# A tuned four-layer transformer kernel on one core: the chains between attention units cut by query tile

## The chip, the cores and the metric

One core of one Trainium2 chip runs the whole program in one launch. The metric is the device time of that launch in microseconds (us); lower is better. A profile of one execution comes with it: its span, and every instruction of TensorE (PE), VectorE (DVE), ScalarE (ACT), GpSimd (POOL) and of SyncE's DMA queue (SP).

## The reference

Two batches (b = 0, 1) of 256 tokens with 128 features pass through four layers, which hold six attentions with 8 or 16 heads. The names of the kernel for them are SA0, CA0 (self and cross attention and a gated feed-forward), CA1 (cross attention and a 256-step scan), SA2, CA2 (self and cross attention and a feed-forward) and CA3 (cross attention, output norm). Only the last three matter here:

```python
# L2: _attn for SA2 (self, triangle mask after the softmax), then for CA2 (keys from the context)
qk = jnp.einsum('bhqd,bhkd->bhqk', q, k)            # 16 heads of 8
a = jax.nn.softmax(qk, axis=-1)                     # SA2: times triu
z = jnp.einsum('bhqk,bhkd->bhqd', a, v)
z = z.reshape(b, s, h * dh)                         # _merge_buggy: NO transpose of heads and tokens
return _ln(resid + z, g, be)
# after CA2: y = relu(x @ w1 + b1) @ w2 + b2; x = _ln(y + x)
# L3 (CA3): q_norm = rmsnorm(x), attention over 512 context rows, out @ Wo, rmsnorm(x + out)
```

The reshape without a transpose has a consequence that the change uses: token rows 0 to 127 of z come from heads 0 to 7 of all 256 queries, and rows 128 to 255 from heads 8 to 15. SA2 has 256 keys, CA2 and CA3 have 512.

## The kernel before

**Units, groups, steps.** Each attention of each batch is a unit, u = 0 to 11, run in order; this text writes CA2.0 for u = 8 (CA2, batch 0) and CA2.1 for u = 9. A unit of 16 heads has four groups g0 to g3 of 4 heads. For a group the kernel does, in this order:

- `scores` (L836): queries against keys, into one of three PSUM banks called `ring`, 8 tiles a group with 512 keys (4 with 256); DVE takes the row maximum of each (`rowmax`, L1259). These scores serve the maximum alone.
- `shift`: DVE makes minus the maximum in two bf16 parts (`shift_p`, L1267 and L1269), PE turns it (L853; for the first group of a unit L849), ACT copies it, and for all but a unit's first group SP moves it into two rows of `q_pack` by a DMA (L784). For the first group of a unit ACT writes `q_pack` itself (L1103).
- `step` (L872): the transposed scores of 128 keys, with the shift inside, into one of two PSUM tiles `st_ps`; ACT takes the exponential of all 1024 columns (`probs_e`, L1092). There are 4 steps a group with 512 keys, 2 with 256. In SA2 POOL multiplies by the triangle (L1511).
- `values` (L909; L898, L901 and L905 in SA2): probabilities times values into `o_ps`, one for each step; `drain` (ACT, L1098), then `finish` (PE L948, DVE L1278 and L1281) writes the four heads of `attn`.

**The chain.** Between a unit and the next unit of the same batch stands a chain of small operations, `chain(u)`. For SA2 it is: `zstore` (SP, L791: `attn` to DRAM), `zload` (SP, L797: back into `z` in the merged layout), `zadd` (DVE, L1299), `stats` (DVE, L1317 to L1330), `pow` (POOL, L1478), `norm` (DVE, L1340), `nT` (PE L819, ACT L1117), `tok` (POOL), `qproj` (PE L988, DVE L1368 and L1369), `qsplit` (DVE L1376 to L1383: three bf16 parts) and `qload` (SP, L732: six DMAs into `q_pack` of the next unit). For CA2 there are three norms (a, b, c), with `relu`, `ffout` and `tokd` between them. All of it works on both query tiles (256 tokens) at once, and starts when the last group of the unit is finished.

**The context of CA3.** For each batch `cnorm` (POOL), `cT` (PE L976, ACT), `kproj` (PE L988, ACT twice), `vproj` (PE L999, ACT), `krest` and `ksplit` (POOL, ACT) and `kload` (SP L771 and L777, seven DMAs) make keys and values of CA3.

**What sets the order.** `schedule()` is a list scheduler that runs when the program is built. It has engine costs for each item (`parts`), must-come-before pairs (`needs`), and picks the item with the least ready time, minus a bonus for its kind (`FIRST`, `CHAIN_FIRST` 0.51, `EXTRA_FIRST` -0.45 for the context items). `AHEAD = 3` lets scores run at most three groups ahead of the group that is being finished. The result, `SCHED`, is one list, and every engine walks it in that order and does its part of each item. Engines meet through semaphores alone, so an instruction that waits holds up everything behind it on its own engine.

Of the kernel before, what the change touches and what calls it, by code (L numbers as in the profile page):

```python
# [30 lines left out]
ALU = mybir.AluOpType  # L31
# [11 lines left out]
PARTS = 3  # L43
# [105 lines left out]
def chain(u):  # L149

    layer = UNITS[u][0]
    norm = lambda tag: [("stats", u, tag), ("pow", u, tag), ("norm", u, tag)]
    nxt = u + 2
    query = [("qproj", nxt), ("qsplit", nxt), ("qload", nxt)]
# [8 lines left out]
    if layer == SA2:  # L163
        return [("zstore", u), ("zload", u), ("zadd", u)] + norm("a") + [("nT", u, "a"), ("tok", u, "a")] + query
    if layer == CA2:
        return ([("zstore", u), ("zload", u), ("zadd", u)] + norm("a") + [("nT", u, "a"), ("tok", u, "a"), ("relu", u), ("ffout", u)]
                + norm("b") + [("tokd", u, "b")] + norm("c") + [("nT", u, "c")] + query)
# [13 lines left out]
def parts(item):  # L181
# [6 lines left out]
    if kind == "values":  # L188
        if UNITS[GROUPS[STEPS[item[1]][0]][0]][0] == SA2:
            return [("PE", 0.9)]  # L190
        return [("PE", 0.73)]
    wide = 2 if len(item) > 1 and kind in ("kproj", "ksplit", "vproj") and KEYS[UNITS[item[1]][0]] == S2 else 1
# [23 lines left out]
def needs():  # L216
# [34 lines left out]
    for u, (layer, b) in enumerate(UNITS):  # L251
        c = [x for x in chain(u) if x[0] != "tok"]
# [10 lines left out]
        for x in chain(u):  # L263
            if x[0] == "tok":
                line([x], ("norm", u, "a"))
                line([("ffout", u)] if layer in (CA0, CA2) else [("zadd" if layer == SA2 else "oproj", u + 2)], x)
# [33 lines left out]
    line([("kload", 11)], ("maskprep",), last_values(7))  # L300
# [12 lines left out]
    line([("relu", 9)], ("ffout", 8))  # L313
# [118 lines left out]
_n = [0] * B  # L432
for _i in SCHED:
    if _i[0] in IN_CHAIN:
        _b = UNITS[_i[1]][1]
        _n[_b] += 1
        CHAIN[_i] = _n[_b]
# [21 lines left out]
def build_program(nc, x_tok, x_t, ctx_tok, ctx_t, probs, mask, w, cols, rows, toks, ident, dist, slopes, tri, ones, out):  # L459
    with ExitStack() as stack:  # L460
# [104 lines left out]
        chain_s = [sem(f"chain{b}") for b in range(B)]  # L565
        q_parts = [sem(f"q_parts{b}") for b in range(B)]
# [5 lines left out]
        z_stored = {u: sem(f"z_stored{u}") for u in z_dram}  # L572
        z_landed = {u: sem(f"z_landed{u}") for u in z_dram}
# [100 lines left out]

        def chained(e, key):
            e.wait_ge(chain_s[UNITS[key[1]][1]], CHAIN[key])

        def source_ready(e, u):
# [4 lines left out]
            elif layer == SA2:  # L683
                taken(e, ("xT", b))
            else:
                taken(e, ("nT", u - 2, {CA0: "a", CA1: "c", CA2: "a", CA3: "c"}[layer]))
# [20 lines left out]
        def _(sp):  # L707
# [4 lines left out]
            for item in SCHED:  # L712
# [6 lines left out]
                elif kind == "qload":  # L719
# [8 lines left out]
                    for n in range(TERMS):  # L728

                        if n == 0 or Q_TERM[n] != Q_TERM[n - 1]:  # L730
                            sp.wait_ge(q_parts[b], PARTS * layer + Q_TERM[n] + 1)
# [53 lines left out]
                elif kind == "zstore":  # L785

                    u = item[1]
                    b = UNITS[u][1]
                    taken(sp, ("finish", GROUP_AT[(u, 3)]))
                    for qt in range(QT):  # L790
                        sp.dma_start(z_dram[u][:, qt * 128:(qt + 1) * 128, :].rearrange("h s d -> s h d"),  # L791
                                     attn[b][:, qt, :].rearrange("p (h d) -> p h d", d=8)).then_inc(z_stored[u], 16)
                elif kind == "zload":
                    u = item[1]
                    b = UNITS[u][1]
                    sp.wait_ge(z_stored[u], 32)
                    sp.dma_start(z[b][:, :, :], z_dram[u].rearrange("(t h) (a r) d -> (h a) t (r d)", t=QT, r=16)).then_inc(z_landed[u], 16)  # L797
# [9 lines left out]
        def _(pe):  # L807
            pe.wait_ge(consts_set, 2)

            def bias_rows(dst, name, n):  # L810

                for i in range(n):
                    pe.matmul(dst[:, i * 128:(i + 1) * 128], ones_row[:, :], row_sb[:, ROW[name], :], start=(i == 0), stop=False, skip_group_check=True)  # L813

            def turn(key, src):

                dst = claim(pe, key)
                for qt in range(QT):
# [114 lines left out]
            for item in SCHED:  # L933
# [20 lines left out]
                elif kind == "oproj":  # L954
# [4 lines left out]
                    if layer != CA3:  # L959
                        bias_rows(dst, f"bo{layer}", QT)  # L960
# [5 lines left out]
                elif kind == "nT":  # L966
                    chained(pe, ("norm", item[1], item[2]))
# [10 lines left out]
                elif kind in ("qproj", "kproj"):  # L978
                    u = item[1]
                    layer, b = UNITS[u]  # L980
                    if kind == "qproj":
                        source_ready(pe, u)
                        src = query_source(u)
# [4 lines left out]
                    nc.tensor.matmul(dst[:, 0:src.shape[1]], W(f"{kind[0]}{layer}"), src, start=True, stop=True).then_inc(full(item), 1)  # L988
                elif kind == "vproj":
# [5 lines left out]
                    if layer != CA3:  # L995
                        bias_rows(dst, f"bv{layer}", KEYS[layer] // 128)
# [14 lines left out]
                elif kind == "relu":  # L1011
                    u = item[1]
                    taken(pe, ("nT", u, "a"))
                    dst = claim(pe, item)
                    nc.tensor.matmul(dst[:, 0:T], W("f1"), XT[UNITS[u][1]][:, :], start=True, stop=True).then_inc(full(item), 1)
                elif kind == "ffout":
# [59 lines left out]
        def _(act):  # L1076
# [7 lines left out]
            for item in SCHED:  # L1084
# [27 lines left out]
                elif kind == "nT":  # L1112
# [4 lines left out]
                    nc.scalar.activation(XT[b][:, :], src[:, 0:T], ACT.Identity, scale=C(g), bias=C(bias) if bias else 0.0).then_inc(free(item), 1)  # L1117
# [100 lines left out]
        def _(dve):  # L1218
# [414 lines left out]
```

## Time and profile before

| | us |
|---|---|
| median of 3 runs | 631.65 (629.17 to 707.47) |
| the profiled execution's own time | 627.04 |
| its span, first to last instruction | 625.2 |
| busy in the span: PE / DVE / ACT / POOL | 531.3 / 307.8 / 266.2 / 123.9 |
| mean granted TensorE clock, share of full speed | 0.929 |

A timeline row reads: start, duration, engine, line, operation, output<-inputs, shape, count, and in brackets how long the engine had been idle before and what ended that. A windows row gives the busy time of each engine in a stretch, then the granted PE clock as a share of 2.4 GHz (0.50 is 1.2 GHz). "SPq" is the issue of DMAs by SP.

### The profile page before, as it was taken

The page shows a single profiled execution, that of the slowest core. Times are in us where ns is not written, and L with a number is a line of the kernel's source. Part 1 is how long each engine was busy: PE and PEld are TensorE (multiplying, and loading weights), DVE is VectorE, ACT ScalarE, POOL GpSimd, SP SyncE. Part 2 cuts the span into 40 slices and gives each one's busy share as a digit, 9 for nine tenths or more (in the row PEclk, how much of TensorE's full clock was granted, in tenths as well). Part 3 has the DMA queues.
Part 4 walks back from the last instruction along what each step waited for, and adds up shares of the span by engine and source line. Part 5 has one row for each costly group of instructions (what it writes and reads, how often), then busy time and mean ns, then how long its engine had stood idle before and what let it go on. Part 6 is the DMA issues. An engine that isn't in the chain of part 4 may idle for free.

```text
span 625.2 us, 10254 instructions
## 1 busy us (share of the span) xinstructions
PE 531.3 (85%) x3840; PEld 278.2 (44%) x3856; DVE 307.8 (49%) x810; ACT 266.2 (43%) x578; POOL 123.9 (20%) x123
## 2 busy tenths in 40 slices
PE   4899888999898777999999999759878899499884
PEld 3565543346355333555555556425424334144332
DVE  4746489966376522000000001736567894587772
ACT  1246546564634362333333331335605557046553
POOL 9314501011110108800000000125721001010000
PEclk9999999999968798999999997769969999679997
DMA  5711310000220200000000000320141010200000
GB/s 139 305 49 41 80 53 25 2 3 2 77 51 8 69 2 1 1 1 0 1 2 0 1 1 3 95 59 3 18 84 21 17 19 2 42 2 22 6 10 10
DMA packets 41482, 20.77 MB, mean 33 GB/s; under 512 B 19464, under 2 KB 40521, under 8 KB 41290
## 3 DMA queue, kind: packets, MB, share of 16 engines
q1 hardware_dynamic: 38560, 15.43, 10.2%
q10 hardware_dynamic: 2872, 4.68, 2.1%
q8 instruction: 31, 0.51, 0.3%
q14 instruction: 19, 0.16, 0.1%
HBM read 6.54 MB, written 0.79 MB: 12 GB/s over the span
## 4 chain that ended last, share of the span: by engine, by line
PE 53%; DVE 22%; issue 7%; DMA 7%; ACT 5%; SPq 4%; POOL 1%; DVEq 0%; ACTq 0%; POOLq 0%
PE st_ps L917 13%; DVE rowmax L1259 13%; PE st_ps L929 9%; PE st_ps L872 7%; PE ring L836 5%; PE o_ps L909 5%; SPq L732 3%; DMA q_pack<-qp 2%; PE ring L813 2%; ACT probs_e L1092 2%; PE ring L988 2%; DMA q_pack<-shift_t 2%; PE ring L999 1%; PE ring L819 1%; DMA z_scratch<-attn 1%
## 5 line engine op out<-in xcount | busy, mean ns | idle before, releaser
L1259 DVE TENSOR_REDUCE rowmax<-ring 128x1 f32<-128x512 f32 (+1 forms) x288 | 183.5, 684 | 39.5 <-PE ring L836 29.6
L1092 ACT ACTIVATE probs_e<-st_ps 128x1024 f32<-128x1024 f32 x144 | 144.8, 1024 | 96.2 <-PE st_ps L872 80.2
L917 PE MATMUL st_ps<-dist_sb,idb_sb 128*128 128x512 bf16 x252 | 97.7, 394 | 0.1
L836 PE MATMUL ring<-k_odd,q_pack 96*128 96x256 bf16 (+1 forms) x224 | 67.2, 360 | 23.4 <-DMA q_pack<-qp 6.5
L1205 ACT ACTIVATE w_sb<-st_ps 64x2 f32<-64x2 f32 x255 | 42.2, 165 | 92.1 <-PE st_ps L929 92.1
L929 PEld LDWEIGHTS st_ps<-w_sb 64*64 64x64 f32 x508 | 47.7, 131 | 59.2 <-ACT w_sb L1205 59.2
L929 PE MATMUL st_ps<-w_sb 64*64 64x2 f32 x508 | 69.4, 204 | 4.2 <-ACT w_sb L1205 4.2
L1439 DVE TENSOR_TENSOR w_sb<-w_sb 64x512 f32<-64x512 f32 x1 | 0.7, 684 | 135.4 <-ACT w_sb L1205 135.4
L1478 POOL TENSOR_TENSOR rs<-ve,half 128x2 f32<-128x2 f32 x20 | 14.1, 706 | 261.8 <-DVE ve L1330 196.9
L872 PE MATMUL st_ps<-q_pack,k_odd 128*128 128x256 bf16 x320 | 56.9, 294 | 7.7 <-DMA q_pack<-shift_t 5.4
L836 PE MATMUL ring<-k_even,q_pack 96*128 96x512 bf16 x128 | 48.3, 407 | 6.8 <-DMA q_pack<-qp 3.7
L836 PEld LDWEIGHTS ring<-k_odd,q_pack 96*128 96x128 bf16 x224 | 21.1, 103 | 55.1 <-DVE rowmax L1259 22.6
L872 PEld LDWEIGHTS st_ps<-q_pack,k_odd 128*128 128x128 bf16 x320 | 30.4, 104 | 30.8 <-issue 9.6
L1495 POOL TENSOR_TENSOR kf<-kf,kp 128x512 f32<-128x512 f32 x8 | 9.3, 1159 | 175.0 <-ACT kf L1140 174.7
L909 PE MATMUL o_ps<-probs_e,v_even 128*16 128x256 f32 x512 | 39.4, 384 | 0.3
L872 PE MATMUL st_ps<-q_pack,k_even 128*128 128x256 bf16 x256 | 39.0, 278 | 0.3 <-ACT probs_e L1092 0.2
L1278 DVE RECIPROCAL rden<-ring 128x8 f32<-128x8 f32 x44 | 9.0, 204 | 60.2 <-PE ring L948 60.1
L872 PEld LDWEIGHTS st_ps<-q_pack,k_even 128*128 128x128 bf16 x256 | 22.4, 99 | 19.2 <-issue 10.4
L909 PE MATMUL o_ps<-probs_e,v_odd 128*16 128x256 f32 (+1 forms) x384 | 28.9, 385 | 0.6
L917 PEld LDWEIGHTS st_ps<-dist_sb,idb_sb 128*128 128x128 bf16 x268 | 25.9, 97 | 5.8 <-issue 0.9
L1103 ACT ACTIVATE q_pack<-ring 2x1024 bf16<-2x1024 bf16 x8 | 8.1, 1012 | 43.3 <-PE ring L849 43.3
L836 PEld LDWEIGHTS ring<-k_even,q_pack 96*128 96x128 bf16 x128 | 11.7, 98 | 31.7 <-DVE rowmax L1259 17.7
(186 smaller groups left out, 636.1 us busy)
## 6 DMA issues: line engine op xcount, KB each, us to landing
q_pack<-qp SPq DMA_DIRECT2D x72, 64.0 KB, 2.0
k_even<-kp SPq DMA_DIRECT2D x24, 128.0 KB
k_odd<-kp SPq DMA_DIRECT2D x24, 128.0 KB, 2.4
w_sb<-in_w ACTq DMA_DIRECT2D x1, 2048.0 KB
k_odd<-kp SPq DMA_DIRECT2D x18, 64.0 KB
tok_sb<-in_toks ACTq DMA_DIRECT2D x1, 832.0 KB, 7.7
q_pack<-shift_t SPq DMA_DIRECT2D x36, 4.0 KB
ctxT_sb<-in_ctx_t SPq DMA_DIRECT2D x1, 512.0 KB, 5.8
```

Source lines behind the costliest of these rows:

```text
L732: sp.dma_start(q_term(u, n)[:, 0:HEADS[layer] * T].rearrange("p (h t) -> p h t", t=T), qp[b][:, Q_TERM[n], :]).then_inc(q_landed[u], 16)
L813: pe.matmul(dst[:, i * 128:(i + 1) * 128], ones_row[:, :], row_sb[:, ROW[name], :], start=(i == 0), stop=False, skip_group_check=True)
L836: last = nc.tensor.matmul(to, q_rows(u, 0, rows_n)[:, h * T + qt * 128:h * T + (qt + 1) * 128], k_rows(u, 0, rows_n)[:, h * n_keys:(h + 1) ...
L872: last = nc.tensor.matmul(to, k_rows(u, 0, rows_n)[:, h * n_keys + kt * 128:h * n_keys + (kt + 1) * 128], q_rows(u, 0, rows_n)[:, h * T:(h ...
L909: last = nc.tensor.matmul(o_ps[32 * j:32 * j + wide, 0:T], v[:, kt, heads_of(gi)[j], :], e[:, j * T:(j + 1) * T], start=(kt == 0), stop=(k ...
L917: nc.tensor.matmul(st_ps[1][:, 0:512], idb_sb[:, :], dist_sb[:, :, :].rearrange("p t k -> p (t k)"), start=True, stop=True)
L929: nc.tensor.matmul(scan_ps[:, (t - 1) * B:t * B], W("at", S_STATE), G[:, t - 1, :], start=False, stop=(t == T - 1), skip_group_check=True) ...
L988: nc.tensor.matmul(dst[:, 0:src.shape[1]], W(f"{kind[0]}{layer}"), src, start=True, stop=True).then_inc(full(item), 1)
L1092: nc.scalar.activation(probs_e[n % 3][:, :], st_ps[n % 2][:, :], ACT.Exp, scale=exp_scale(STEPS[n][0])).then_inc(exp_done, 1)
L1205: nc.scalar.activation(G[:, t, :], scan_ps[:, (t - 1) * B:t * B], ACT.Silu).then_inc(scan_g, 1)
L1259: nc.vector.tensor_reduce(rowmax[gi % 2][:, qt, j0:j0 + n], src[:, :].rearrange("p (h k) -> p h k", h=n), AX_X, ALU.max)\
L1478: nc.gpsimd.tensor_tensor(rs[b][:, :], ve[b][:, :], half[:, 0:QT], ALU.pow).then_inc(chain_s[b], 1)
```

## The change

Each item of the chains of SA2 and CA2 gets a last index t = 0 or 1, the query tile, and is done for 128 tokens. `zstore`, `zload` and the rest of tile 0 need heads 0 to 7 alone, and so wait for group g1 of the unit, not for g3. Each tile has its own semaphores. Only `qload` stays whole and waits for both tiles.

```diff
+    if layer == SA2:
+        return [("zstore", u, t), ("zload", u, t), ("zadd", u, t)] + norm("a") + [("nT", u, "a", t), ("tok", u, "a", t)] + query
...
     for u, (layer, b) in enumerate(UNITS):
+        if layer in (SA2, CA2):
+            for t in range(QT):
+                line([x for x in chain(u, t) if x[0] != "tok"], ("finish", GROUP_AT[(u, 2 * t + 1)]))
...
-    line([("kload", 11)], ("maskprep",), last_values(7))
+    line([("kload", 11)], ("maskprep",), last_values(7), ("zload", 7, 1))
+    line([("cnorm", 11)], ("step", STEP_AT[(GROUP_AT[(8, 0)], 2)]))
+    line([("cT", 11), ("step", STEP_AT[(GROUP_AT[(8, 2)], 0)])])
+    line([("ksplit", 11), ("step", STEP_AT[(GROUP_AT[(8, 3)], 3)])])
+    for u in (7, 9):
+        line([("qload", u + 1), ("zstore", u, 1)])
+        line([("zadd", u, 1)], ("shift", GROUP_AT[(u + 1, 0)]))
...
-                    taken(sp, ("finish", GROUP_AT[(u, 3)]))
+                    taken(sp, ("finish", GROUP_AT[(u, 2 * t + 1)]))
                     for qt in range(QT):
-                        sp.dma_start(z_dram[u][:, qt * 128:(qt + 1) * 128, :].rearrange("h s d -> s h d"),
-                                     attn[b][:, qt, :].rearrange("p (h d) -> p h d", d=8)).then_inc(z_stored[u], 16)
+                        sp.dma_start(z_dram[u][8 * t:8 * (t + 1), qt * 128:(qt + 1) * 128, :].rearrange("h s d -> s h d"),
+                                     attn[b][:, qt, t * 64:(t + 1) * 64].rearrange("p (h d) -> p h d", d=8)).then_inc(z_stored[(u, t)], 16)
...
-                    sp.dma_start(z[b][:, :, :], z_dram[u].rearrange("(t h) (a r) d -> (h a) t (r d)", t=QT, r=16)).then_inc(z_landed[u], 16)
+                    sp.dma_start(z[b][:, t, :], z_dram[u][8 * t:8 * (t + 1)].rearrange("h (a r) d -> (h a) (r d)", r=16)).then_inc(z_landed[(u, t)], 16)
```

In these lines 7 is SA2.1, 8 CA2.0, 9 CA2.1 and 11 CA3.1. The pair of `cT` of CA3.1 and the first step of CA2.0's g2 says that `cT` comes before that step. The order of the program up to the first `zstore` of SA2.0 is the same in both kernels. Three places show what moved.

PE, from the end of CA2.0's g1 to the first steps of g2. Line 948 (after the change 1000) is the turn of `finish`, 836 (888) a score tile, 853 (905) the shift, 872 (924) a step, 909 (961) values. Before:

```order
L948 MATMUL ring<-id_sb,o_sb 128x128 x2
L836 MATMUL ring<-k_even,q_pack 128x512 x2
L872 MATMUL st_ps<-q_pack,k_even 128x256 x8
L836 MATMUL ring<-k_even,q_pack 128x512 x2
L872 MATMUL st_ps<-q_pack,k_even 128x256 x4
L836 MATMUL ring<-k_even,q_pack 128x512
L853 MATMUL ring<-idb_sb,shift_p 8x128 x2
```

After:

```order
L1000 MATMUL ring<-id_sb,o_sb 128x128 x2
L905 MATMUL ring<-idb_sb,shift_p 8x128 x2
L888 MATMUL ring<-k_even,q_pack 128x512 x10
L905 MATMUL ring<-idb_sb,shift_p 8x128 x2
L888 MATMUL ring<-k_even,q_pack 128x512 x6
L1028 MATMUL ring<-id_sb,cn 128x128 x4
L905 MATMUL ring<-idb_sb,shift_p 8x128 x2
L871 MATMUL ring<-id_sb,nrm 128x128
L924 MATMUL st_ps<-q_pack,k_even 128x256 x8
```

Between the finish of g1 and the first step of g2 stood two score tiles; now there stand the 16 tiles of CA2.1's g0 and g1, the turned context (L1028) and a norm of tile 0 (L871).

SP, from the first store of SA2 on. 791 (843) is `zstore`, 797 (849) `zload`, 732 (784) `qload`, 771 and 777 (823 and 829) `kload`, 784 (836) a shift. Before:

```order
L791 DMA z_scratch<-attn 128x16x8 x2
L784 DMA q_pack<-shift_t 2x4x256
L797 DMA z<-z_scratch 128x2x128
L732 DMA q_pack<-qp 8x16x256 x6
L771 DMA k_odd<-kp 8x16x512 x6
L777 DMA k_odd<-w_sb 1x16x512
L791 DMA z_scratch<-attn 128x16x8 x2
L797 DMA z<-z_scratch 128x2x128
```

After, from the store of SA2.0's tile 1 on:

```order
L843 DMA z_scratch<-attn 128x8x8 x2
L836 DMA q_pack<-shift_t 2x4x256
L849 DMA z<-z_scratch 128x128
L843 DMA z_scratch<-attn 128x8x8 x2
L849 DMA z<-z_scratch 128x128
L784 DMA q_pack<-qp 8x16x256 x6
L843 DMA z_scratch<-attn 128x8x8 x2
L849 DMA z<-z_scratch 128x128
```

The seven key DMAs of CA3.1 no longer stand between the queries of CA2.0 and the store of SA2.1; they now stand after the two shifts of CA2.1's g0 and g1.

PE, from the last steps of CA2.1 to the first scores of CA3.0. 819 (871) turns a norm, 988 (1041) is the query projection. Before:

```order
L909 MATMUL o_ps<-probs_e,v_even 16x256 x12
L948 MATMUL ring<-id_sb,o_sb 128x128 x2
L819 MATMUL ring<-id_sb,nrm 128x128 x2
L988 MATMUL ring<-XT,w_sb 128x256
L836 MATMUL ring<-k_odd,q_pack 128x512 x10
```

After:

```order
L1041 MATMUL ring<-XT,w_sb 128x128
L961 MATMUL o_ps<-probs_e,v_even 16x256 x8
L871 MATMUL ring<-id_sb,nrm 128x128
L1000 MATMUL ring<-id_sb,o_sb 128x128 x2
L1068 MATMUL ring<-XT,w_sb 128x128
L865 MATMUL ring<-row_sb,ones_row 128x128
L1079 MATMUL ring<-w_sb,hT 128x128
L888 MATMUL ring<-k_odd,q_pack 128x512 x10
```

The query projection of CA3.0 stood behind the last values of CA2.1; now its second half stands ahead of the last two of them, and the turn, relu and feed-forward of CA2.1's tile 0 stand ahead of CA3.0's scores.

## Rows read from the trace of the kernel before

**Rows 1.** The page, part 1: busy us, share of span, instructions.
```profile
PE 531.3 (85%) x3840; PEld 278.2 (44%) x3856; DVE 307.8 (49%) x810; ACT 266.2 (43%) x578; POOL 123.9 (20%) x123
```

**Rows 2.** Windows: stretch, length, busy PE, PEld, DVE, ACT, POOL, PEclk, DMA share, GB/s.
```profile
461.30:503.70 42.40, 37.11 (x252) 15.17 (x252) 35.91 (x81) 19.40 (x25) 2.16 (x3) 0.88 0.17 35
503.70:531.90 28.20, 26.50 (x249) 11.45 (x248) 18.33 (x58) 19.21 (x27) 3.20 (x5) 1.00 0.09 11
531.90:541.30 9.40, 1.75 (x7) 0.83 (x8) 2.88 (x10) 0.81 (x2) 0.38 (x1) 0.75 0.41 71
541.30:572.50 31.20, 28.24 (x172) 11.48 (x170) 27.05 (x72) 14.21 (x19) 3.56 (x5) 0.80 0.00 1
...
485.00:501.00 16.00, 13.51 (x102) 5.53 (x98) 14.24 (x34) 8.60 (x13) 0.00 (x0) 1.00 0.05 14
```

**Rows 3.** Timeline of DVE at the starts of units.
```profile
461.77 4.88 DVE L1259 TENSOR_REDUCE rowmax<-ring 128x1 f32<-128x512 f32 x8 [2.41 <-PE ring L836]
...
473.11 0.43 DVE L1299 TENSOR_TENSOR r<-z,X 128x256 f32<-128x256 f32 x1 [2.27 <-DMA z<-z_scratch]
...
477.83 0.60 DVE L1340 TENSOR_SCALAR nrm<-r,mv,rs 128x128 f32<-128x128 f32 x2
...
541.75 1.89 DVE L1259 TENSOR_REDUCE rowmax<-ring 128x1 f32<-128x512 f32 x3 [5.05 <-PE ring L836]
```

**Rows 4.** The chain that ended last, in order of time.
```profile
452.71 0.45 PE ring L819 x2
...
454.64 0.48 DVE qp L1368
...
535.14 0.66 SPq L732
...
538.52 2.53 DMA q_pack<-qp
```

**Rows 5.** Timeline of PE: CA3.1's context, then values, a step and a finish.
```profile
442.79 0.60 PE L976 MATMUL ring<-id_sb,cn 128*128 128x128 f32 x4
...
444.54 1.02 PE L988 MATMUL ring<-cT,w_sb 128*128 128x512 f32 x2
...
445.40 1.05 PE L999 MATMUL ring<-w_sb,cT 128*128 128x128 f32 x8
...
573.37 0.62 PE L909 MATMUL o_ps<-probs_e,v_odd 128*16 128x256 f32 x8
573.93 0.61 PE L872 MATMUL st_ps<-q_pack,k_odd 128*128 128x256 bf16 x4
...
583.71 0.41 PE L948 MATMUL ring<-id_sb,o_sb 128*128 128x128 f32 x2 [0.27 <-ACT o_sb L1098]
```

**Rows 6.** Timeline of ACT: four steps with nothing else to wait for.
```profile
576.86 3.85 ACT L1092 ACTIVATE probs_e<-st_ps 128x1024 f32<-128x1024 f32 x4
```

**Rows 7.** Timeline of SP's queue.
```profile
455.15 4.41 SPq L732 DMA_DIRECT2D q_pack<-qp  x6
459.74 3.89 SPq L771 DMA_DIRECT2D k_odd<-kp  x6
463.68 0.58 SPq L777 DMA_DIRECT2D k_odd<-w_sb  x1
464.30 3.50 SPq L791 DMA_DIRECT2D z_scratch<-attn  x2
...
509.47 1.34 SPq L791 DMA_DIRECT2D z_scratch<-attn  x2
```

**Rows 8.** Windows in which PE has little but score tiles.
```profile
209.00:211.00 2.00, 0.78 (x2) 0.19 (x2) 1.97 (x6) 0.47 (x1) 1.42 (x2) 1.00 0.00 0
211.00:213.00 2.00, 0.78 (x3) 0.23 (x3) 2.00 (x6) 0.00 (x0) 0.43 (x1) 0.85 0.07 13
213.00:215.00 2.00, 1.35 (x6) 0.62 (x7) 1.76 (x5) 0.56 (x1) 0.00 (x0) 0.50 0.48 140
...
464.00:467.00 3.00, 2.71 (x5) 0.42 (x4) 2.80 (x6) 0.00 (x0) 0.00 (x0) 0.50 0.76 134
```

More of the change, by code:

```diff
@@ L146, in tiles, with halved, span, columns @@
     return [(qt, j, n) for qt in range(QT) for j in range(0, 4, n)]
-def chain(u):
+WHOLE = {"stats": 3, "pow": 3, "norm": 3, "nT": 3, "tok": 3, "tokd": 3, "zstore": 2, "zload": 2, "zadd": 2, "relu": 2, "ffout": 2, "qproj": 2, "qsplit": 2,
+         "attnT": 2, "oproj": 2, "outmul": 2}
+def halved(item):
+    return len(item) > WHOLE[item[0]]
+def span(item):
+    return (item[-1],) if halved(item) else tuple(range(QT))
+def columns(item):
+    return slice(item[-1] * 128, (item[-1] + 1) * 128) if halved(item) else slice(0, T)
+def rest(item):
+    return item[WHOLE[item[0]]:]
+def chain(u, t=None):
     layer = UNITS[u][0]
-    norm = lambda tag: [("stats", u, tag), ("pow", u, tag), ("norm", u, tag)]
+    end = () if t is None else (t,)
+    norm = lambda tag: [("stats", u, tag, *end), ("pow", u, tag, *end), ("norm", u, tag, *end)]
     nxt = u + 2
-    query = [("qproj", nxt), ("qsplit", nxt), ("qload", nxt)]
+    query = [("qproj", nxt, *end), ("qsplit", nxt, *end), ("qload", nxt)]
     if layer == SA0:
@@ L265, in needs @@
                 line([x], ("norm", u, "a"))
[L266 removed]
+                line([("ffout", u)] if layer == CA0 else [("oproj", u + 2)], x)
     for u in (0, 1):
@@ L312, in needs @@
         line([("glu", 3, f)], ("ffout", 2))
-    line([("relu", 9)], ("ffout", 8))
+    for t in range(QT):
+        line([("relu", 9, t)], ("ffout", 8, t))
     line([("win", 4)], ("ffout", 3))
@@ L673, in loaded, with chain_sem, query_parts, source_ready @@
                 e.wait_ge(in_rest, 80)
+        def chain_sem(key):
+            return chain_s[UNITS[key[1]][1]][span(key)[0]]
         def chained(e, key):
-            e.wait_ge(chain_s[UNITS[key[1]][1]], CHAIN[key])
-        def source_ready(e, u):
+            e.wait_ge(chain_sem(key), CHAIN[key])
+        def query_parts(u):
+            layer, b = UNITS[u]
+            return [(q_parts[b][t], PARTS * (layer if t == 0 else layer - CA2)) for t in range(QT if layer >= CA2 else 1)]
+        def source_ready(e, u, end=()):
             layer, b = UNITS[u]
```

171 lines of the change are left out of this document (93 added, 78 removed).

## The prediction

> **What bounds the kernel now.** I read the page first. PE is busy 85% of the span, DVE 49% [rows 1], so no engine is full everywhere and the stages have to be read one by one. The order of the program is the same in both kernels up to the first store of SA2.0; what comes before stays as it is. For the rest I took windows between marks that the timeline gives. From CA2.0's first score tile to the last row maximum of CA2.1's g1 (48 tiles) DVE is busy 35.91 of 42.40 us [rows 2]: DVE sets the pace. From there to the last values of CA2.1 PE is busy 26.50 of 28.20: PE sets it. Then come 9.40 us in which nearly nothing runs: the chain of CA2.0 is late, and the next score waits for its queries. The chain that ended last shows why: first query DMA issued at 535.14, last landed at 541.05 [rows 4], first row maximum at 541.75 after 5.05 us idle [rows 3]. The start of CA2.0 looks alike, with 2.41 us idle, and a bit later DVE waits 2.27 us for z of SA2.1 [rows 3], since that store stood behind seven key DMAs on SP [rows 7].
>
> I go through the program in five terms, each the shift of a mark against the kernel before.
>
> **Term 1, start of CA2.0 (before: 461.3).** CA3.1's context leaves SA2.1: on PE 0.60, 1.02 and 1.05 = 2.67 us [rows 5]. A turn and a projection of tile 0 enter (0.6 by estimate, somewhat over half of the 0.45 and its like for both tiles [rows 4]). So SA2.1's g1 ends some 2 us earlier. The late tile's turn now stands behind the finish of g2 and not ahead of it, which gives part of it back; from the turn to the first query part lay 1.93 us (452.71 to 454.64) [rows 4], and this stays. The six DMAs took 4.41 us to issue, since the last part came late [rows 7]; a half `qsplit` should end that (six at 0.65 = 3.9). Together: first score at 459.3, -2.0. Bounds: 0 (the turn of SA2.1's tile 0, also ahead of the first score, is what comes last) and -4 (all 2.67 plus the issue gain).
>
> **Term 2, the 48 tiles.** DVE's work in the new order: 48 row maxima at 4.88/8 = 0.61 [rows 3] is 29.3; six shifts and two finishes, each two or three small operations and by estimate 0.5, are 4.0; SA2.1's late tile 1.2 and CA2.0's early tile 1.2 (four to five operations each), CA2.1's query parts 2.2 (eight halves, less what falls ahead of the first tile). Sum 37.9. What a half costs I take from two rows: a 128x128 operation 0.30 (0.60 for two), a 128x256 one 0.43 [rows 3]; two halves are thus 0.15 dearer than a whole. Before, DVE was free for 6.5 us of the 42.4, of which 2.27 was the wait for z; that wait goes, as the key DMAs no longer stand ahead of the store. I keep 3.4. 41.3 us, so the mark is at 459.3 + 41.3 = 500.6, against 503.7: -3.1. Bounds: 39 (no idle) and 43 (idle as before).
>
> The Trainium skill, page "Perfetto Trace Analysis", section "Optimizing Scalar/DVE Operations", says that each operation of DVE carries a fixed access overhead, about 60 ns on SBUF, so that small pieces cost throughput where the engine is saturated, while splitting may help where bubbles are elsewhere. By 60 ns instead of the rows' 0.15 the halves of this term would cost about 0.7 us less; the rows decide.
>
> **Term 3, the backlog.** This term decides. The rows of the new order show 16 score tiles in one piece, ten and six, between the finish of CA2.0's g1 and the first step of g2; before, two tiles stood there. PE works in order, so the exponentials of ACT stop from about 485 until the mark. Before, all 16 steps of CA2.0 had been run when the 48 tiles were read (16 of 0.96 are 15.4 of ACT's 19.40 busy us of that window); in the stretch 485 to 501 alone ACT was busy 8.60 us [rows 2]. Now 8 steps have been run, 24 are left. DVE cannot use what ACT loses: it was already the bound, and it reads the same tiles. The scores have run ahead, but the next unit's scores wait for the chain anyway.
>
> Before, the rest (16 steps, 16 tiles) took 28.2 us. Listed by rows it is 16 x (0.61 + 0.62) for steps and values [rows 5], 16 x 0.39 for tiles (two in 0.78) [rows 8] and about 4.3 by estimate for finishes, shifts and CA2.0's chain: 30.2 of work in 28.2, factor 0.93, as rows overlap. To it are added 8 steps, 8 x 1.23 x 0.93 = 9.2; the context, 2.67 x 0.93 = 2.5; two finishes of 0.41, 0.8; the halves, 0.5. That is 28.2 + 13.0 = 41.2 us: last values at 500.6 + 41.2 = 541.8, against 531.9: +9.9. Bounds for these 24 steps: ACT's own pace, worked out in the first rival (32 us), and the whole pace of before, 28.2/16 = 1.76 a step, with the context on top (45).
>
> **Term 4, into CA3.0.** Before, 9.4 us lay between the last values and the first score [rows 2]. Now the late half of the query projection stands ahead of the last two values. It can start some 2.2 us before they end (two exponentials are still to come, 0.96 each [rows 6]), the first part is ready 0.7 later (estimated, the second half of the 1.93 above), and from first issue to first score it was 5.96 (535.14 to 541.10). -2.2 + 0.7 + 5.9 = 4.4. First score at 546.2, +4.9. Bounds 3 and 7. The turn, relu and feed-forward of CA2.1's tile 0, also put ahead of the scores, lie beside the landing. If that cover is gone, since tile 0 of CA2.1 is late, they cost 1 to 2 us.
>
> **Term 5, CA3.0 and the end.** The chain of CA2.1 has 31.2 us from the first score to the last norm, DVE busy 27.05 of it [rows 2]. The second halves cost 1.3 more (9 operations at 0.15), CA3.1's first query half comes in (1.5), and what tile 0 did before the first score goes out (2.3): +0.5 with a half query at the end. CA3.1 is unchanged. Bounds -2 and +3.
>
> **Sum.** +4.9 + 0.5 = +5.4 us. Against the profiled execution: 627.04 + 5.4 = 632.4. The median of the runs shown lies 4.6 above that execution; on it: 631.65 + 5.4 = 637.05, so 637. Slower by 0.9%; about 2% is what a measurement of this kernel tells from no change.
>
> **The rivals.**
>
> *The backlog is worked off at ACT's pace* (not slower). Four steps with nothing beside them took 3.85 us [rows 6]. 24 steps at 0.96 are 23.1; what else ACT did in the window of 28.2 us was 19.21 - 15.4 = 3.8 for four groups [rows 2], so 5.8 for six; the context, five passes over 512 columns, 3 by estimate: 31.9 us. Last values at 532.5, +0.6; first score 536.9, -4.4; total -3.9: 627.7. It decides once PE needs less than 1.3 us a step with all that stands between. For it: matmuls overlap, a PE row's length is not its cost. Against it: PE was busy 26.50 of 28.20 us at 16 steps in 28.
>
> *The clock falls in the run of scores.* Where PE had little but tiles at DVE's pace (0.78 busy in 2.00 us), the granted clock went from 1.00 over 0.85 to 0.50, from 2.4 to 1.2 GHz [rows 8]. The new order makes a longer such run. Tiles alone keep their pace at 1.2 GHz (five in 3.0 us with DVE 2.80 busy [rows 8]), but the steps behind them start at half speed: 2 to 5 us of PE-bound work at twice its length is +1 to +2.5, and the turns in the run add 1. 637 + 3 = 640.
>
> The Trainium skill, page "TensorE: Matmul & The Clock Gate", section "Loop structure matters more than you think", says that a copy of the result out of PSUM by DVE between dense matmuls does not cool PE. By that rule the clock stays and 637 stands; rows 8 speak against it here, as the matmuls between the maxima are not dense.
>
> *The late tile's chain ends last, not the backlog.* Before, from the store of CA2.0 (509.47 [rows 7]) to the first query issue (535.14) lay 25.7 us. The finish of g3 now comes after g2 (four steps, context and chain, about 9 us) and g3 (four steps and eight tiles, (4.9 + 3.1) x 0.93 = 7.4), near 516.5, and its store stands behind seven key DMAs, whose like made a store take 3.50 us to issue instead of 1.34 [rows 7]. 516.5 + 25.7 + 2 = 544.2, first score 550.2, +8.9: 641.
>
> *Over 2% slower.* The last two together with a term 5 of +3: 646 and more.
>
> *The gaps close as meant and more* (over 2% faster). This needs 12.6 us. DVE's idle time ahead of CA2.0, ahead of CA3.0 and at the wait for z is 2.41 + 5.05 + 2.27 = 9.7 [rows 3], so I see no likely way.
>
> **Chances.** Forecast 0.36, ACT's pace 0.22, clock 0.22, late chain 0.11, over 2% slower 0.06, the rest 0.03. The range, 626.5 to 645, takes in the first four with their bounds. Faster by over 2%: 0.03. Slower by over 2% (above 644.3): 0.09. Within: 0.88.
>
> **What would show it.** Term 1: first rowmax of 512 keys near 459.7 in CA2.0. Term 2: no wait for z_scratch at `zadd`; 48th tile near 500. Term 3: a gap of about 15 us between two exponentials inside CA2.0, then steps at 1.5 to 1.7 us each to about 542. Term 4: DVE idle at CA3.0's start about as before or less, and the last values about 4.4 us ahead of the first score. The clock rival shows as PEclk 0.50 from about 495. I am wrong if the gap is there and CA3.0 starts before 541 (then PE had slack that its rows hide), or if the gap is absent.

## The result, and the profile after

The changed kernel takes 644.77 us (median of 4, 641.63 to 647.47) against 630.45 before: ratio 1.0232, interval 1.0167 to 1.0297. A second set of runs, on another chip, gave 643.93 against 630.47, 1.0208 (1.0188 to 1.0229). So it is 13.5 to 14.3 us slower, clear of the noise; 5.4 had been forecast. Runs in which the chip was in its slow state (one of the four of before, 707.47) stand in the medians and ranges and not in the ratios.

The profiled execution has a span of 642.5 us, 17.3 more than that of before. It is more than the medians differ, since the profiled execution of before (627.04) is 3.4 us under its median. 2.5 of the 17.3 lie in the part where both kernels do the same (the first query DMA behind the scan is issued at 395.69, before at 393.16). All five profiles of the changed order, with filler and without, have that DMA between 395.45 and 395.82; why is not shown, and no term of the prediction holds it. Marks are therefore compared by the stretch between two of them.

Windows of the changed kernel, columns as in [rows 2]. The first four are its stages, which answer to the first four there; the last three are places where the clock is down:

```profile
461.30:503.10 41.80, 35.04 (x171) 11.91 (x169) 35.56 (x82) 11.35 (x17) 3.03 (x6) 0.70 0.08 16
503.10:549.30 46.20, 41.76 (x350) 18.82 (x350) 25.33 (x80) 30.86 (x43) 7.44 (x12) 0.91 0.13 25
549.30:554.70 5.40, 1.96 (x10) 1.23 (x11) 2.17 (x10) 1.21 (x3) 1.47 (x3) 0.79 0.39 80
554.70:590.50 35.80, 31.01 (x178) 12.32 (x179) 28.29 (x76) 15.24 (x21) 3.11 (x6) 0.75 0.02 3
492.00:506.00 14.00, 11.84 (x33) 3.80 (x32) 11.18 (x25) 2.61 (x5) 1.46 (x3) 0.50 0.09 10
518.00:522.00 4.00, 3.99 (x24) 1.21 (x24) 3.60 (x10) 0.58 (x1) 0.00 (x0) 0.57 0.53 131
574.00:579.00 5.00, 5.00 (x22) 2.00 (x22) 2.81 (x7) 1.28 (x2) 0.55 (x1) 0.50 0.02 3
```

The loss stands in the second row: the backlog behind the 48 tiles takes 46.20 us where it took 28.20. ACT was busy for 11.35 us of the first stage, before 19.40. CA3.0 takes about 4 us more (36.1 against 32.3 between the same two marks, see the table below), at a lower clock.

DVE's timeline at the starts of units, which answers to [rows 3], and SP's, which answers to [rows 7]:

```profile
461.69 1.29 DVE L1312 TENSOR_REDUCE rowmax<-ring 128x1 f32<-128x512 f32 x2 [1.06 <-PE ring L888]
...
470.88 0.28 DVE L1352 TENSOR_TENSOR r<-z,X 128x128 f32<-128x128 f32 x1
...
491.85 1.29 DVE L1312 TENSOR_REDUCE rowmax<-ring 128x1 f32<-128x512 f32 x2 [1.64 <-PE ring L888]
...
555.32 2.48 DVE L1312 TENSOR_REDUCE rowmax<-ring 128x1 f32<-128x512 f32 x4 [1.81 <-PE ring L888]
```

```profile
455.20 4.10 SPq L784 DMA_DIRECT2D q_pack<-qp  x6
459.35 1.08 SPq L843 DMA_DIRECT2D z_scratch<-attn  x2
```

What the change is made for works: DVE's idle time ahead of CA2.0 went from 2.41 to 1.06 us and ahead of CA3.0 from 5.05 to 1.81, the wait for z is gone, and the store of SA2.1's late tile takes 1.08 us, not 3.50.

ACT's timeline, from the last exponential of CA2.0's g1 to the first of g2, and a second hole a little later:

```profile
486.01 1.02 ACT L1145 ACTIVATE probs_e<-st_ps 128x1024 f32<-128x1024 f32 x1 [2.15 <-PE st_ps L924]
...
497.86 0.37 ACT L1161 ACTIVATE shift_t<-ring 8x256 bf16<-8x256 bf16 x1 [7.26 <-PE ring L905]
502.97 0.69 ACT L1178 ACTIVATE cT<-ring,col_sb 128x512 f32<-128x512 f32 x1 [4.74 <-PE ring L1028]
...
505.28 1.94 ACT L1145 ACTIVATE probs_e<-st_ps 128x1024 f32<-128x1024 f32 x2 [0.39 <-PE st_ps L924]
...
515.13 1.04 ACT L1145 ACTIVATE probs_e<-st_ps 128x1024 f32<-128x1024 f32 x1
...
521.41 1.02 ACT L1145 ACTIVATE probs_e<-st_ps 128x1024 f32<-128x1024 f32 x1 [4.46 <-PE st_ps L924]
```

PE's timeline at four places: the first steps behind the run of tiles, two steps a little later, the wait ahead of the second hole, and one in CA3.0:

```profile
504.18 1.92 PE L924 MATMUL st_ps<-q_pack,k_even 128*128 128x256 bf16 x8
...
513.07 0.61 PE L924 MATMUL st_ps<-q_pack,k_even 128*128 128x256 bf16 x4
...
514.17 0.61 PE L924 MATMUL st_ps<-q_pack,k_even 128*128 128x256 bf16 x4
516.22 0.33 PE L871 MATMUL ring<-id_sb,nrm 128*128 128x128 f32 x1 [1.44 <-DVE nrm L1392]
...
573.11 0.79 PE L865 MATMUL ring<-row_sb,ones_row 1*128 1x128 f32 x2 [0.90 <-DVE rowmax L1312]
573.83 0.80 PE L1079 MATMUL ring<-w_sb,hT 128*128 128x128 f32 x2
574.42 1.06 PE L924 MATMUL st_ps<-q_pack,k_odd 128*128 128x256 bf16 x4
```

No exponential for 18.3 us (487.03 to 505.28), as the order of the program says; the first two steps behind it take 1.92 us at 1.2 GHz. A step in CA3.0 takes 1.06 us, while one at 2.4 GHz takes 0.61.

### The profile page after: what moved, and what is told of

Same layout as the page of the kernel before. It is cut to its first block, busy times and chain, and to the rows that moved or that the text cites. A ratio compares the mean times of both kernels' runs of the same rounds, so it can differ in the third digit from the quotient of the medians.

```text
span 642.5 us, 10404 instructions
## 1 busy us (share of the span) xinstructions
PE 547.6 (85%) x3852; PEld 284.6 (44%) x3868; DVE 318.2 (50%) x850; ACT 269.0 (42%) x586; POOL 128.5 (20%) x139
## 4 chain that ended last, share of the span: by engine, by line
PE 57%; DVE 22%; ACT 6%; issue 6%; DMA 4%; SPq 4%; POOL 0%; DVEq 0%; ACTq 0%; POOLq 0%
DVE rowmax L1312 14%; PE st_ps L969 12%; PE st_ps L981 8%; PE st_ps L924 8%; PE o_ps L961 5%; PE ring L888 5%; SPq L784 4%; DMA q_pack<-qp 3%; PE ring L1041 3%; PE ring L865 2%; ACT probs_e L1145 2%; PE ring L1052 2%; PE ring L1000 1%; PE o_ps L950 1%; PE ring L871 1%
## 5 line engine op out<-in xcount | busy, mean ns | idle before, releaser
L1536 POOL TENSOR_TENSOR rs<-ve,half 128x1 f32<-128x1 f32 (+1 forms) x28 | 17.3, 619 | 263.3 <-DVE ve L1384 188.3
L888 PE MATMUL ring<-k_even,q_pack 96*128 96x512 bf16 x128 | 53.1, 450 | 7.1 <-DMA q_pack<-qp 3.3
L924 PE MATMUL st_ps<-q_pack,k_even 128*128 128x256 bf16 x256 | 41.7, 292 | 0.3 <-ACT probs_e L1145 0.3
L1000 PE MATMUL ring<-id_sb,o_sb 128*128 128x128 f32 x88 | 17.9, 286 | 9.6 <-ACT o_sb L1151 8.7
```

The lines of the kernel that those rows point to most:

```text
L888: last = nc.tensor.matmul(to, q_rows(u, 0, rows_n)[:, h * T + qt * 128:h * T + (qt + 1) * 128], k_rows(u, 0, rows_n)[:, h * n_keys:(h + 1) ...
L924: last = nc.tensor.matmul(to, k_rows(u, 0, rows_n)[:, h * n_keys + kt * 128:h * n_keys + (kt + 1) * 128], q_rows(u, 0, rows_n)[:, h * T:(h ...
L1000: last = nc.tensor.transpose(dst[:, qt * 128:(qt + 1) * 128], o_sb[gi % 2][:, qt * 128:(qt + 1) * 128], id_sb[:, :])
L1536: nc.gpsimd.tensor_tensor(rs[b][:, ts], ve[b][:, ts], half[:, ts], ALU.pow).then_inc(chain_sem(item), 1)
```

## The experiments

Theory A: the run of score tiles costs, since the steps behind it come late. Rivals: the halves cost (B), the context on a busy PE costs (C), and inside A, the clock and not the late steps. An order added or taken out lets `schedule()` choose all that follows anew, so a run can differ from its base in more than the lines shown. All ratios are to the kernel before on the same chip. The stretches of the last four columns are read from the timeline of each profiled execution: from the first maximum of CA2.0 to `shift_p` of CA2.1's g1, from there to the last `drain` of CA2.1 (backlog), to the first maximum of CA3.0, and on to the first query DMA of CA3.1. They are of one execution each, the ratios of all.

| kernel | median us | ratio (interval) | 48 tiles | backlog | to CA3.0 | CA3.0 |
|---|---|---|---|---|---|---|
| before | 628.68 to 630.47 | 1 | 41.9 | 28.2 | 9.9 | 32.3 |
| changed | 644.77 | 1.0232 (1.0167 to 1.0297) | 41.4 | 46.2 | 6.0 | 36.1 |
| changed, again | 643.93 | 1.0208 (1.0188 to 1.0229) | 40.4 | 46.0 | 6.2 | 35.8 |
| halves_only | 628.29 | 0.9988 (0.9953 to 1.0023) | 42.8 | 34.5 | 3.1 | 33.4 |
| no_run | 632.03 | 1.0058 (1.0020 to 1.0097) | 46.6 | 32.2 | 4.7 | 34.7 |
| run_alone | 643.92 | 1.0240 (1.0204 to 1.0276) | 41.0 | 40.3 | 11.2 | 32.4 |
| run_half | 635.58 | 1.0110 (1.0071 to 1.0149) | 43.5 | 33.5 | 10.7 | 32.3 |
| fill | 645.89 | 1.0237 (1.0169 to 1.0305) | 41.9 | 45.6 | 6.0 | 35.8 |
| fill2 | 642.80 | 1.0202 (1.0141 to 1.0263) | 41.5 | 43.7 | 5.7 | 32.7 |
| fill3 | 639.65 | 1.0140 (1.0118 to 1.0162) | 41.3 | 43.7 | 6.2 | 33.4 |
| ctx_whole | 637.34 | 1.0128 (1.0070 to 1.0187) | 47.1 | 29.5 | 9.8 | 32.3 |
| late_halves | 635.40 | 1.0101 (1.0064 to 1.0137) | 44.5 | 30.7 | 5.9 | 34.8 |
| start_fill | 629.75 | 1.0004 (0.9974 to 1.0034) | 42.3 | 28.2 | 9.8 | 32.2 |
| halves_fill | 629.24 | 0.9975 (0.9943 to 1.0008) | 42.1 | 32.0 | 3.2 | 33.0 |

### Which part of the change costs

**halves_only.** The changed kernel with the context's orders taken out:

```diff
-    line([("kload", 11)], ("maskprep",), last_values(7), ("zload", 7, 1))
-    line([("cnorm", 11)], ("step", STEP_AT[(GROUP_AT[(8, 0)], 2)]))
-    line([("cT", 11), ("step", STEP_AT[(GROUP_AT[(8, 2)], 0)])])
-    line([("ksplit", 11), ("step", STEP_AT[(GROUP_AT[(8, 3)], 3)])])
+    line([("kload", 11)], ("maskprep",), last_values(7))
```

> The changed kernel with CA3.1's context back inside SA2.1 (its three added orders and the wait of its key DMAs for the late tile's z taken out); the chains stay cut by tile. In the program's order two score tiles then stand between the finish of CA2.0's g1 and the first step of g2, as in the kernel before. Theory A, the run of 16 score tiles is what costs (the exponentials stand still some 18 us and the granted clock falls to 0.50): without it the time falls back to the kernel before or a bit under it, 626 to 632 us, no gap of more than 5 us between exponentials inside CA2, clock 1.00 from 485 to 505. Theory B, the halves cost (more DVE operations, and PE and DVE waiting in their order for each small step of two chains): 637 or more, though the gap is gone.

628.29: the whole loss is gone, and B falls. The longest pause of the exponentials inside CA2 is 4.7 us, and the clock from 485 to 505 is 1.00, both as theory A said (over the whole first stretch below it is 0.84, in the kernel before 0.88). Nothing is won on the kernel before either. Its windows of the first two stages:

```profile
465.00:507.80 42.80, 39.11 (x267) 15.77 (x265) 38.22 (x96) 20.61 (x27) 4.39 (x9) 0.84 0.17 33
507.80:542.30 34.50, 30.62 (x249) 13.53 (x245) 22.63 (x78) 20.33 (x30) 4.21 (x8) 0.90 0.10 15
```

The way into CA3.0 shrinks from 9.9 to 3.1 us, while the backlog grows from 28.2 to 34.5: the small steps of the chain now stand in PE's order between its steps, and PE waits for them there (3.8 us without work in this stretch, before 1.7). Part of it is the clock, 0.90 here: in the profile of halves_fill below, with 1.00 over this stretch, it takes 32.0.

**no_run.** The changed kernel with one order more:

```diff
+    line([("step", STEP_AT[(GROUP_AT[(8, 2)], 0)]), ("scores", GROUP_AT[(9, 0)], 2)])
```

> The changed kernel with one order added: the first step of CA2.0's g2 comes before the third score tile of CA2.1's g0. CA3.1's context stays inside CA2.0 and the chains stay cut; only the run of score tiles is gone (two stand there, then the context, then steps). Theory A (the run costs): 628 to 635 us. Theory B (the halves cost) or theory C (the context on a busy PE inside CA2.0 costs): 638 or more, with the exponentials in a steady row.

632.03. The context stays where the change puts it, and with the run gone 10 to 11 us are back. What is left over halves_only, 3.7 us by the medians, goes with the context's place (the two intervals just touch). DVE's timeline and PE's show its price there:

```profile
490.36 1.29 DVE L1313 TENSOR_REDUCE rowmax<-ring 128x1 f32<-128x512 f32 x2 [0.63 <-PE ring L889]
495.05 1.29 DVE L1313 TENSOR_REDUCE rowmax<-ring 128x1 f32<-128x512 f32 x2 [3.40 <-PE ring L889]
```

```profile
490.55 1.06 PE L1029 MATMUL ring<-id_sb,cn 128*128 128x128 f32 x4
491.40 1.91 PE L925 MATMUL st_ps<-q_pack,k_even 128*128 128x256 bf16 x8
493.11 1.25 PE L1042 MATMUL ring<-cT,w_sb 128*128 128x512 f32 x2
494.20 0.60 PE L925 MATMUL st_ps<-q_pack,k_even 128*128 128x256 bf16 x4
494.63 0.60 PE L889 MATMUL ring<-k_even,q_pack 96*128 96x512 bf16 x2
```

Context and three steps stand ahead of the next tiles, all but the last step at half clock, and DVE, which sets the pace, has none for 3.40 us.

**run_alone.** The kernel before, with nothing but the run:

```diff
+    line([("scores", GROUP_AT[(9, 1)], 7), ("step", STEP_AT[(GROUP_AT[(8, 2)], 0)])])
```

> The kernel before, whole chains and context where it was, with one order added: the last score tile of CA2.1's g1 comes before the first step of CA2.0's g2, so that the run of score tiles stands there without anything else of the change. Theory A: 638 to 646 us, a gap of some 15 us between exponentials, clock 0.50 in most of it, last values of CA2.1 about 10 us or more later than in the kernel before. Theory B or C: within 4 us of the kernel before.

643.92, +15.2: by the medians the run alone costs as much as the whole change. By the four stretches of the table it is +12.6 (the changed kernel +17.4, less 2.6 by its earlier start); in this profile 5.4 us more lie ahead of the first query DMA behind the scan (398.51), where nothing was changed. Its windows (the two stages, and the run), and ACT's rows at both ends of the run:

```profile
467.30:508.40 41.10, 32.92 (x168) 10.82 (x165) 35.33 (x78) 11.48 (x16) 2.16 (x3) 0.75 0.17 34
508.40:548.70 40.30, 37.07 (x332) 15.71 (x332) 18.82 (x60) 27.09 (x35) 2.87 (x4) 0.93 0.06 8
492.00:508.40 16.40, 12.16 (x36) 2.55 (x36) 15.31 (x32) 1.50 (x4) 0.00 (x0) 0.65 0.05 13
```

```profile
489.88 1.02 ACT L1093 ACTIVATE probs_e<-st_ps 128x1024 f32<-128x1024 f32 x1 [1.06 <-PE st_ps L873]
...
510.27 1.94 ACT L1093 ACTIVATE probs_e<-st_ps 128x1024 f32<-128x1024 f32 x2 [0.59 <-PE st_ps L873]
```

In the run DVE is full (15.31 of 16.40 us) and reads its tiles no sooner than before: 41.0 us for the 48, against 41.9. So ACT's pause buys nothing, and PE has all the pushed steps still to do.

**run_half.** The same with `("scores", GROUP_AT[(9, 0)], 7)` in place of the tile of g1.

> The kernel before with a shorter run: the last score tile of CA2.1's g0 (not g1) comes before the first step of CA2.0's g2, so 13 tiles stand in a row instead of the 21 of the run alone. The run alone measured 643.92 against 628.68, +15.2. If the cost is the steps pushed behind the run (each at PE's 1.1 us for step and values, plus the clock): four steps fewer are pushed, +5 to +9, 634 to 638 us. If the cost is a threshold of the clock alone: +10 or more, or nearly nothing.

635.58. By the program's order 13 of CA2.0's 16 steps are done at the mark, in the run alone 8. So it is three pushed steps, not the four that the expectation counts. Three lengthen the backlog by 5.3 us, eight by 12.1. The cost grows with the steps pushed; no threshold shows.

**ctx_whole.** The kernel before with the context's three orders of the change and that of no_run.

> The kernel before, whole chains, with CA3.1's context moved into CA2.0 and the first step of g2 ahead of CA2.1's third score tile, so that no run of tiles stands there. The same context without a run, with cut chains, measured 632.03 against 628.29 with the context in SA2.1, +3.7. If the context costs that by itself (2.67 us of PE in a stretch that PE sets, and six passes of ACT): +2 to +4, 631 to 633 us. If it was the context and the cut chains getting in each other's way: within 1.5 of the kernel before.

637.34, +6.9: more than either side had said. 5.2 us of it lie in the 48 tiles, as in no_run. Whole chains seem to pay more (6.9) than cut ones over their own base (3.7), but its interval, 1.0070 to 1.0187, is too wide to say so.

**late_halves.** halves_only, in which both tiles wait for the last group:

```diff
-                line([x for x in chain(u, t) if x[0] != "tok"], ("finish", GROUP_AT[(u, 2 * t + 1)]))
+                line([x for x in chain(u, t) if x[0] != "tok"], ("finish", GROUP_AT[(u, 3)]))
```

> Cut chains, context in SA2.1, but tile 0 of SA2's and CA2's chains starts only when the last group is finished, as tile 1 does: the price of the halves without their early start. The cut chains with the early start measured 628.29 against 628.68. By the forecast's prices (0.15 us for each DVE operation done twice, some 9 in a chain, four chains) and with six half operations in the wait before CA3.0: +2 to +5, 631 to 634. If halves overlap so well that they cost nothing: within 1.5 us of the kernel before; the early start then gains nothing either.

635.40, +4.9. The halves cost some 5 us (4 to 9 by the interval), and the early start of tile 0 earns about as much (635.40 against 628.29, each with its own runs of the kernel before: 5 us): together, nothing.

### What of it is the clock

**fill.** The changed kernel with an idle matmul behind each tile of the run:

```diff
                 last.then_inc(full(("scores", gi, i)), 1)
+                if gi in (GROUP_AT[(9, 0)], GROUP_AT[(9, 1)]):
+                    keep_clock(1)
```

> The changed kernel in the same order, with one matmul of 512 columns into the idle step tile behind each of the 16 score tiles of CA2.1's g0 and g1 (its result is overwritten by the next step). It adds no work to any other engine. If the fallen clock is a term of its own: PEclk 1.00 in the run and behind it, and 638 to 642 us, 3 to 6 less than the changed kernel. If only the late steps cost: 644 to 646, whatever the clock shows. If the filler itself gets in the way of the maxima: 647 or more.

645.89, as if the clock cost nothing. But this run didn't test it: the clock came back from 495 on and was 0.50 again from 506 to 508, behind a wait of PE of 1.14 us ahead of the last shift, and so the first steps were as slow as without filler. The dips at 518 and 574 are there too (0.66 and 0.50 in the two stretches from 518 to 522, 0.50 from 574 to 579). One of its four executions took 638.73 at a mean clock of 0.932, the others 644.63 to 648.77 at 0.909 to 0.914.

**fill2.** Filler also there: `keep_clock` 3 ahead of g0's shift, 6 behind the last tile and 4 behind `cT`.

> The changed kernel in the same order, with idle matmuls behind each of the 16 score tiles as before, and also where PE waits at the end of the run: three behind the tile ahead of the shift of CA2.1's g0, six behind the last tile and four behind the turned context. In the first filler run the clock was 1.00 during the tiles but fell to 0.50 again in the 1.14 us wait for the last shift, and the first steps ran at half speed to 509 as without filler. Theory, the clock behind the run is a term: PEclk 1.00 from 497 to 512, first exponentials 0.95 us apart in PE's pace instead of up to 1.9 a step, last values 2 to 3 us earlier, 641 to 643 us. Rival, the late steps alone: 644 or more though the clock is up.

642.80; the interval reaches over that of the changed kernel, so the time alone decides nothing. Its profile has PEclk 1.00 over the backlog, which takes 43.7 us and not 46.2 or 46.0. But it is a profile of the fastest of the four executions (638.57 at a mean clock of 0.929; the others took 642.34 to 643.89 at 0.921 and 0.922). In it PE waits as in the changed kernel at the two later places, with no filler there, and the clock stays up behind both:

```profile
515.78 0.33 PE L871 MATMUL ring<-id_sb,nrm 128*128 128x128 f32 x1 [1.44 <-DVE nrm L1396]
...
570.63 0.48 PE L865 MATMUL ring<-row_sb,ones_row 1*128 1x128 f32 x2 [0.90 <-DVE rowmax L1316]
571.04 0.49 PE L1083 MATMUL ring<-w_sb,hT 128*128 128x128 f32 x2
571.37 0.60 PE L932 MATMUL st_ps<-q_pack,k_odd 128*128 128x256 bf16 x4
```

So a wait of this length does not bring the clock down by itself; what else decides is not shown.

**after_again.** The changed kernel unedited, beside fill3.

> The changed kernel itself once more, unedited, beside the next one on the same chip. It measured 644.77 in four runs (641.63 to 647.47). Its profile had the clock at 0.50 from 492 to 508, at 0.58 from 518 to 522 and at 0.50 from 574 to 579. Theory: the dips at 518 and 574, behind waits of PE of 1.44 and 0.90 us, come in some executions and not in others, and are part of the spread; median 642 to 646.

643.93. That the later dips come in some executions and not in others is not borne out for this kernel: the second profile has them at the same places (0.59 from 518 to 522, 0.50 from 574 to 579), and its four runs lie within 1.5 us at mean clocks of 0.909 to 0.911.

**fill3.** fill2 with four idle matmuls more at each of two waits of PE:

```diff
+                    if item == ("nT", 8, "c", 0):
+                        pe.wait_ge(exp_done, STEP_AT[(GROUP_AT[(8, 3)], 1)] + 1)
+                        keep_clock(4)
...
+                    if item[1:] == (9, 1):
+                        pe.wait_ge(exp_done, STEP_AT[(GROUP_AT[(10, 0)], 3)] + 1)
+                        keep_clock(4)
```

> The changed kernel with the filler of the second filler run (through the 16 tiles and the waits behind them) and two more pieces of four idle matmuls: ahead of the turned norm c of CA2.0's tile 0, where PE stood 1.44 us, and behind the relu matmul of CA2.1's tile 1, where it stood 0.90 us before the clock fell in CA3.0. If the fallen clock at these three places is what makes the changed kernel dearer than its late steps: 638 to 641 us, some 4 to 6 under the changed kernel, and PEclk 1.00 through CA2.1's backlog. If only the first dip is a steady cost: 642 to 643, as in the second filler run.

639.65, 4.3 less than the same order without filler on the same chip, intervals apart. Its windows for the run, the backlog and CA3.0, and PE's rows where the changed kernel's clock fell:

```profile
492.00:506.00 14.00, 12.86 (x62) 4.90 (x59) 11.34 (x25) 2.45 (x5) 1.45 (x3) 1.00 0.09 10
503.30:547.00 43.70, 40.42 (x360) 18.14 (x358) 25.17 (x80) 30.65 (x43) 7.43 (x12) 1.00 0.14 27
553.20:586.60 33.40, 29.85 (x190) 12.26 (x192) 28.59 (x78) 15.16 (x22) 3.10 (x6) 0.81 0.01 3
```

```profile
570.29 1.03 PE L900 MATMUL st_ps<-dist_sb,idb_sb 128*128 128x512 bf16 x4
571.36 0.48 PE L865 MATMUL ring<-row_sb,ones_row 1*128 1x128 f32 x2
571.77 0.49 PE L1089 MATMUL ring<-w_sb,hT 128*128 128x128 f32 x2
572.09 0.60 PE L932 MATMUL st_ps<-q_pack,k_odd 128*128 128x256 bf16 x4
```

So the clock is 4.3 us by the medians; by the stretches it is 2.4 in the backlog and 2.6 in CA3.0. With it held the change still costs 9.2. The single pieces of filler can't be credited each with its part: in fill2's profile the backlog and CA3.0 (32.7 us) had no dip at the two later places with no filler there. What the added pieces may do is make steady what came in one execution of fill2: fill3's mean clock is 0.924 to 0.931 in all four.

**start_fill and halves_fill.** The same idle matmuls at the starts of CA2.0 and CA3.0, in the kernel before (4 and 8 ahead of the first score, 1 behind each of ten tiles, 3 ahead of the shift) and in halves_only (4 ahead of CA2.0's first score, none ahead of CA3.0's).

> The kernel before in its own order, with idle matmuls of 512 columns into the idle step tile: four ahead of CA2.0's first score, eight ahead of CA3.0's, one behind each of the ten score tiles that follow, three behind the last of these. In the kernel before the clock is 0.50 from 541.3 to 549 and 0.70 from 549 to 557, and much the same at CA2.0. If the half clock of the starts is paid where PE leads again (first turn, two steps and three tiles, some 5 us at twice their length, twice): 2 to 5 us faster, 624 to 627. If DVE's pace covers it or the filler stands in the way: within 1 us, or slower by up to 2.

> The cut chains with the context back in SA2.1 (628.29 us, no difference from the kernel before) with the same filler at the starts of CA2.0 and CA3.0, without the eight ahead of CA3.0, where PE waits 0.56 us only. Theory as for the kernel before with filler: 2 to 4 us less than without, 624 to 627. Rival: 628, since in the halves kernel the clock is back sooner (0.84 mean in CA3.0's first 31 us against 0.80).

629.75 and 629.24, both the same as the kernel before: theory, 624 to 627 in both, fails, and the rivals hold. The filler held the clock (in start_fill 0.99 from 461 to 545, 0.94 from 549 to 557), yet no stretch of start_fill differs from the kernel before by over 0.5 us. At these starts DVE sets the pace, and half a clock on PE is hidden.

## Why the prediction was wrong in size

The direction and the mechanism named as deciding were right, and 644.77 lies just within the range; the size was 8.9 us short. It is also above the 644.3 that the prediction gave a chance of 0.09. The rival for that case put three things together, the clock, a late chain and a term 5 of +3: the first and the last came, the late chain did not. By the stretches of the profiled executions the change is +14.8 us where the terms gave +5.4.

**Term 1** said -2.0: measured -2.6 (the first maximum at 461.69, less the 2.5 of the unchanged part, against 461.77). **Term 2** said that the mark moves by -3.1: measured -3.1. That it fits is luck in part. DVE's work in the stretch was put at 37.9 us and its idle time at 3.4; the windows show 35.56 and 6.2. The wait for z went as said, but new waits of 1.22 and 1.64 us for score tiles came in its place, and the two errors cancel. **Term 4** said that 5.0 us go between the last values and CA3.0: 3.9 went.

**Term 3, the backlog, failed: 41.2 us said, 46.2 measured.** The pause of the exponentials and the 24 steps left are as read from the order (18.3 us instead of about 15). The price of a pushed step with its values was right too: 1.10 us from one to the next at full clock, 1.14 said. The runs split the miss in two. Eight steps and two finishes were put at 10.0 us; in run_alone, which pushes them and nothing else, they cost 12.1. The context and the halves were put at 3.0; what is left of the 18.0 us by which the backlog grew is 5.9.

In each part a cause can be named, with single profiles as evidence. The clock was put at nothing in the sum: with it held (fill2, fill3) the backlog takes 43.7, 2.5 us less. Only 1.0 of this lies at the first steps (from the mark to the turned norm c of tile 0 it is 13.1 us, with filler 12.1 in both runs), 1.5 lie behind that turn, where the clock is down a second time (518 to 522). The cut chain in PE's order was put at 0.5: in halves_only, where no step is pushed, the backlog takes 34.5 us against 28.2, and 32.0 in halves_fill at clock 1.00. So a good part of what Term 4 wins ahead of CA3.0 is paid in the backlog; in the changed kernel PE stands 1.44 us for norm c of tile 0 alone. And PE and ACT start empty behind the run: the first exponential begins 2.2 us behind the mark, before 1.4 (2.0 with the clock held). None of these was tested by itself.

**Term 5 failed: +0.5 said, +3.8 measured.** The clock is down again from 574 to 579, behind PE's wait of 0.90 us; in the two profiles without that dip CA3.0 takes 32.7 and 33.4 us (fill2, fill3) against 32.3, which is +0.4 and +1.1, near the term.

**The rivals.** ACT's pace: ACT was busy 30.86 of 46.20 us and PE 41.76, so ACT did not set the pace of the backlog as a whole, though for some us at a time it was full (512 to 516). The clock: it fell as this rival said and was down where the steps began, but it was priced at 3 us for one place, and given 0.22 beside the forecast, as if it were another case. It belonged in the sum: both profiles of the unedited changed kernel show it at the same places. The late tile's chain did not end last by itself: its first query DMA is issued at 548.79, as the last values are done. It ran inside the backlog, in PE's order.

The rule cited ahead from the Trainium skill, page "TensorE: Matmul & The Clock Gate", section "Loop structure matters more than you think", speaks of dense matmuls between two copies; taken for single tiles it would have kept the clock. The trace does not bear that out: ten tiles followed one another on PE in 5.59 us with only DVE's maxima between them, at 0.50. The same page, section "A second HAM failure mode: psum-queue depth-cycling", tells of a kernel that cycles through PSUM banks and in which PE's short pauses between groups of matmuls come often enough for the clock to go up and down. The trace agrees in part: just ahead of the falls at 491, 518 and 574 PE's longest waits were 1.02, 1.44 and 0.90 us. But the wait of 1.44 us was for a norm and not for a bank, and in fill2's profile the same waits, 1.44 and 0.90 us, left it at 1.00.

## What to carry to other kernels

Where one in-order engine feeds two others, count in its new order what is pushed behind a long piece for the engine that is already full: the other engine's pause is paid later in full, plus a refill. A due time that was meant for one small item (here `cT` ahead of a step, with `cnorm` held back behind another step) can move the step and not the item, when the item's bonus is low. That it does so here is read from the order; no run took it away alone. One more order, the step ahead of the third tile, gave back 10 of 14 us. Cutting a chain in two pays only as far as its early half starts early; here both sides were about 5 us. And a chain that starts early stands in the order of an engine that may be full by then.

## What was not expected of the hardware

At 1.2 GHz the tiles alone did not bring the clock back: in the changed kernel it stayed at 0.50 from 492 to 506 while PE was busy 11.84 of 14 us. With one idle matmul behind each tile (fill) it came back among the tiles: their rows are of 0.61 to 0.63 us up to 494.21 and of 0.38 from 494.92 on. The same wait of PE was followed by a fall in one profile and not in another: 1.44 us ahead of norm c in the changed kernel (0.57 from 518 to 522) and in fill2 (1.00). And holding the clock where DVE sets the pace was worth nothing, 629.75 against 629.37, while in the changed kernel, where PE leads in the backlog, it was worth 4.3 us.
